# Graph attention over two steps: the second guess ahead of the tie passes, logits between the attention products, VectorE's slots in line

## The diff under test

Three things. In step 1's `keep`, the second guess for the next group (`early_probe`, and with it the wait for the first guess's probes) stands ahead of both tie passes (`share`), where it stood between them; step 0 makes one early guess and has nothing to move. On TensorE each pair of logit matmuls is issued behind one pass of the attention product, where all seven pairs stood behind the whole product; ScalarE's evictions follow the same order. VectorE's slots are written out in line, one after the other, where eight of them were a loop; the other engines keep their loop.

```diff
+        def slots_in_line(step_fn):
+
+            step_fn(-1, 1, False, False, True)
+            for g in range(GROUPS):
+                step_fn(g, g % 2, g > 0, True, g < GROUPS - 1)
+            step_fn(GROUPS, GROUPS % 2, True, False, False)
...
                         pe.wait_ge(kept_ready, per_tile(step, g - 1, a) + 1)
+                        if begin:
+                            pe.wait_ge(q_loaded[a], 32 * (GROUPS * step + g + 2))
                         for k in range(PASSES + 1):
...
                                 last.then_inc(pt_used, 1)
-
-                    def logits(a):
-                        pe.wait_ge(q_loaded[a], 32 * (GROUPS * step + g + 2))
-                        for k, (c, n) in enumerate(CHUNKS):
-                            i = (a * NC + k) % 2
-
-                            wait(pe, lg_copied, NC * per_tile(step, g + 1, a) + k - 1)
-                            pe.matmul(lg[i][:, 0:n], qh[a][:, :], kt[:, c:c + n], start=True, stop=False)
-                            pe.matmul(lg[i][:, 0:n], ql[a][:, :], kt[:, c:c + n], start=False, stop=True).then_inc(lg_done, 1)
+                                if begin:
+                                    logits(a, k - 1)
+
+                    def logits(a, k):
+                        c, n = CHUNKS[k]
+                        i = (a * NC + k) % 2
+
+                        wait(pe, lg_copied, NC * per_tile(step, g + 1, a) + k - 1)
+                        pe.matmul(lg[i][:, 0:n], qh[a][:, :], kt[:, c:c + n], start=True, stop=False)
+                        pe.matmul(lg[i][:, 0:n], ql[a][:, :], kt[:, c:c + n], start=False, stop=True).then_inc(lg_done, 1)
...
                             for k in range(PASSES):
                                 copy_bank(base + a * PASSES + k, (a * PASSES + k) % 2, min(BLOCKS, NT - k * BLOCKS))
+                                if begin and k >= 1:
+                                    copy_logits(a, k - 1)
...
                         if begin:
-
-                            for k, (c, n) in enumerate(CHUNKS):
...
+                            for k in range(NC - 1 if end else 0, NC):
+                                copy_logits(a, k)
...
                         else:
+                            if begin:
+                                for p in range(EARLY[step] - 1):
+                                    dve.wait_ge(probed, PROBE_PASSES * (rounds(step, g + 1) + p + 1))
+                                    together(early_probe(1 - par, p))
                             for a in range(TILES):
                                 share(a)
                                 dve.drain().then_inc(kept_ready, 1)
-                                if begin and a < EARLY[step] - 1:
-                                    dve.wait_ge(probed, PROBE_PASSES * (rounds(step, g + 1) + a + 1))
-                                    together(early_probe(1 - par, a))
...
-                slots(slot, dve)
+                slots_in_line(slot)
```

More of the change, by code:

```diff
@@ L468, in slot @@
                             attend(a)
-                        if begin:
-                            logits(a)
+                        elif begin:
+                            pe.wait_ge(q_loaded[a], 32 * (GROUPS * step + g + 2))
+                            for k in range(NC):
+                                logits(a, k)
                     if end:
@@ L605, in slot, with copy_logits @@
                                 graph(a, half)
+                    def copy_logits(a, k):
+                        c, n = CHUNKS[k]
+                        m = min(n, N - c)
+                        act.wait_ge(lg_done, NC * per_tile(step, g + 1, a) + k + 1)
+                        act.activation(es[a][:, c:c + m], lg[(a * NC + k) % 2][:, 0:m], ACT.Copy).then_inc(lg_copied, 1)
                     for a in range(TILES):
```

## The computation

```python
def _adj_from_feats(Xa, W1, W2, W3):
    logits = (Xa @ W1) @ W2 @ (Xa @ W3).T / TAU
    # per row: keep the largest entries up to 0.9 of the softmax mass
    # (nucleus, sort order breaks ties), softmax over what is kept
    ...
    return jax.nn.softmax(masked, axis=1)
S = S + eye(n)
Rf = S / clip(S.sum(axis=1, keepdims=True), 1e-12)
Rb = S / clip(S.sum(axis=0), 1e-12)[:, None]
Xf, Xb, Xa = X, X, X
for s in range(2):
    A = _adj_from_feats(Xa, W1, W2, W3)
    Xf = Rf @ Xf
    Xb = Rb @ Xb
    Xa = A @ Xa
    Z = Z + (Xf @ U1[s] + Xb @ U2[s] + Xa @ U3[s])
```

## The kernel as it stood

| | |
|---|---|
| median of 3 runs | 2721.86 us (2718.79 to 2722.99) |
| the profiled execution, its own time | 2721.55 us |
| its span | 2718.7 us |
| mean granted TensorE clock | 0.926 |
| TensorE busy | 2147.6 us (79%) |
| VectorE busy | 2045.1 us (75%) |
| ScalarE busy | 1254.9 us (46%) |
| the chain that ended last | TensorE 48%, VectorE 26%, ScalarE 9%, issue 9% |

### One profiled run, no edit

How to read it: one execution, slowest core, us unless ns; L and a number is a source line. 1 busy time by engine, 2 the same in 40 slices (tenths; PEclk the granted TensorE clock), 3 DMA queues, 4 the chain that set the end, 5 groups by cost and what they waited for, 6 DMA issues and landing times.

```text
span 2718.7 us, 31649 instructions
## 1 busy us (share of the span) xinstructions
PE 2147.6 (79%) x8542; PEld 1466.4 (54%) x8542; DVE 2045.1 (75%) x5740; ACT 1254.9 (46%) x1684; POOL 118.6 (4%) x171
## 2 busy tenths in 40 slices
PE   2759985899898989236897999595999999998755
PEld 1537764677676767123345556263565566566344
DVE  2387788787887878851588788888887888788873
ACT  3435442555445555004345665362555655654331
POOL 1010000000000000000000000000000000000001
PEclk9979997999999999668998999797999999999877
DMA  5344443344444441002220211111112111211100
GB/s 127 115 106 99 102 92 88 86 104 97 98 104 116 116 115 50 10 2 95 85 79 1 70 38 46 46 36 45 35 41 64 40 48 52 70 31 39 38 16 20
DMA packets 94430, 180.97 MB, mean 67 GB/s; under 512 B 8832, under 2 KB 54336, under 8 KB 94272
## 3 DMA queue, kind: packets, MB, share of 16 engines
q1 hardware_dynamic: 86784, 135.07, 16.5%
q0 software_dynamic: 7488, 44.31, 8.4%
HBM read 158.89 MB, written 20.45 MB: 66 GB/s over the span
## 4 chain that ended last, share of the span: by engine, by line
PE 48%; DVE 26%; ACT 9%; issue 9%; DVEq 4%; DMA 2%; SPq 0%; POOL 0%; ACTq 0%; POOLq 0%
PE ax L453 20%; PE sg L526 11%; DVE e L1147 5%; PE tr L433 5%; DVE w L996 3%; ACT e L625 3%; DVE found L1000 3%; PE lg L463 3%; DVE w L852 2%; PE op L498 2%; ACT pt L589 2%; ACT e L652 2%; PE op L506 1%; PE lg L464 1%; DVEq L777 1%
## 5 line engine op out<-in xcount | busy, mean ns | idle before, releaser
L526 PE MATMUL sg<-feat,slab 128*128 128x257 f32 (+1 forms) x2704 | 896.4, 488 | 44.5 <-DMA slab<-in_adjt 44.5
L526 PEld LDWEIGHTS sg<-feat,slab 128*128 128x128 f32 x2704 | 507.6, 190 | 420.8 <-issue 320.6
L670 ACT ACTIVATE junk<-e,minus_t 128x3327 bf16<-128x3327 f32 x144 | 442.2, 3071 | 265.2 <-DVE minus_t L845 217.7
L589 ACT ACTIVATE pt<-tr 128x512 f32<-128x512 f32 (+1 forms) x442 | 239.2, 558 | 667.1 <-PE tr L433 664.5
L433 PE MATMUL tr<-ident,e 128*128 128x128 f32 x1352 | 210.8, 284 | 259.2 <-DVEq L1165 171.5
L453 PE MATMUL ax<-xa,pt 128*128 128x256 f32 x1352 | 335.6, 395 | 86.6 <-ACT pt L589 86.6
L433 PEld LDWEIGHTS tr<-ident,e 128*128 128x128 f32 x1352 | 174.8, 147 | 301.3 <-DVEq L1165 129.1
L453 PE MATMUL ax<-feat,pt 128*128 128x256 f32 x1352 | 329.4, 389 | 6.3 <-ACT pt L589 6.3
L453 PEld LDWEIGHTS ax<-xa,pt 128*128 128x128 f32 x1352 | 254.8, 198 | 123.4 <-ACT pt L589 53.7
L852 DVE SCALAR_TENSOR_TENSOR w<-e,tx 128x3327 f32<-128x3327 f32 x84 | 309.6, 3686 | 7.6 <-issue 0.5
L453 PEld LDWEIGHTS ax<-feat,pt 128*128 128x128 f32 x1352 | 249.9, 194 | 42.4 <-ACT pt L589 8.4
(11 more groups left out here) (249 smaller groups left out, 1811.3 us busy)
## 6 DMA issues: line engine op xcount, KB each, us to landing
slab<-in_adjt SPq DMA_DIRECT2D x104, 448.0 KB, 3.4
xa<-in_adjt POOLq DMA_DIRECT2D x52, 832.0 KB, 8.7
slab<-in_adjt SPq DMA_DIRECT2D x104, 384.0 KB, 3.2
part_dram<-part SPq DMA_DIRECT2D x26, 256.0 KB, 4.0
part<-part_dram SPq DMA_DIRECT2D x26, 256.0 KB, 3.9
xa<-in_x SPq DMA_DIRECT2D x1, 3328.0 KB, 15.7
qh<-q_hi SPq DMA_DIRECT2D x52, 64.0 KB, 2.4
ql<-q_lo SPq DMA_DIRECT2D x52, 64.0 KB, 2.6
```

The costliest lines, as they stand in the source:

```text
L526: last = pe.matmul(dst, slab[p % 2][:, b, :], rhs, start=j == 0, stop=step == 0 and j == NT - 1)
L589: act.activation(pt[i][:, 0:blocks * P], tr[i][:, 0:blocks * P], ACT.Copy).then_inc(tr_copied, 1)
L670: act.activation(junk[:, 0:N], es[a][:, 0:N], fn, bias=minus_t[:, a:a + 1], accum_out=into[:, a:a + 1]).then_inc(probed, 1)
```

## Timing with the edit

Change in run time: -1.8%.

| | before | after |
|---|---|---|
| median | 2722.43 us (2718.79 to 2724.54, 4 runs) | 2673.11 us (2672.58 to 2674.16, 4 runs) |
| ratio | | 0.9823, 95% interval 0.9809 to 0.9836 |
| span of the profiled execution | 2718.7 us | 2670.9 us |
| step 0: start of the kernel to the last `keep` of the step | 1177.4 us | 1138.4 us |
| step 1: first to last `keep` | 1239.5 us | 1228.4 us |

The kernel is faster by 49 us (1.8%), where some 100 us were forecast. The last two lines are read from the starts of the full-width pass of `keep`, the first one of each group: step 0 gave the 39 us, step 1 only 11 us of the 66 us expected of it.

A forecast was written before the change was run, and what follows sets the result against it. It took VectorE and TensorE to bound step 1 by turns and TensorE step 0. Gains of 66 us (guess), 34 us (step 0's logits) and a few us (slots in line) summed to about -100 us: 2620 us, 2570 to 2680.

The forecast's parts named there:

- the 66 us expected of it: Step 1: gain from making the second guess ahead of both tie passes, 5.5 us in each of 12 slots.
- is in the count above: Step 1: interleaved logits help only slots TensorE bounds, with no gain added beyond the 66 us.
- the ping-pong: TensorE and ScalarE alternating on a tile's logits: 4.5 us for 2.8 us of work; interleaving saves 3.4 us a slot.
- The second guess: Step 1: made ahead of both tie passes, its probes start about 5.9 us earlier; 66 us over 12 slots.
- both waits: Step 1, waits tied to the second guess's probes: TensorE idles 14.70 us, VectorE 5.93 us; each shrinks about 5.9 us.
- The logits in step 0: Step 0: evictions hidden behind products by interleaving; most of 12 x 3.4 = 41 us comes off, put at 34 us.
- in step 0 the chain runs through TensorE in every slot: Step 0: premise that TensorE is on the chain in every slot, behind the 34 us for interleaved logits.
- The slots in line: VectorE's slots written in line: removes addresses taken from registers, worth a few us at most.
- The way to the other side: VectorE's new code late at branches: two more 5 us waits in each of 26 slots, 2880 us; slower 0.06.

## Looking back

### Why the prediction was wrong

**The main cause.** The change made the start of the attention product wait for the queries of the next group, and in step 1 that wait undid most of the gain. The loads stand in SyncE's order behind the store of the finished output, and that store behind VectorE's normalization and GpSimd's last six operations. In eight slots of step 1 TensorE's first transposes waited for that load, on the chain that ended last. Their idle time was 96.7 us, part of which TensorE would have spent waiting for VectorE's tie pass; what it cost shows in VectorE, which waited 2.3 to 3.6 us for the first logits in ten slots of step 1, 29.8 us in all, where it did not wait before. With the loads issued one slot earlier the kernel took 2642.06 us instead of 2673.11, and with step 1's logits put back behind the attention product 2644.02 us: 31 and 29 us, from two sides, and in neither kernel is one of those ten waits left. Together with the 49 us measured this makes some 80 us of the 100 us forecast. The other 20 us are about what GpSimd's operations cost that now run beside VectorE's: with two of three of them left out the kernel with early queries took another 21.4 us less.

**The step that failed.** The prediction said of the interleaving that in step 1 "it helps only the slots that TensorE bounds, and is in the count above". It priced the ping-pong that the interleaving removes, and not the wait that the diff moved with it, although the wait is one of the diff's own lines. The trace of before held the rest, here in one slot of step 1 (start, us, engine, line, operation):

```profile
1744.54 1.97 PE L433 MATMUL tr<-ident,e 128*128 128x128 f32 x8 [16.92 <-DVEq L1169]
...
1756.98 2.64 SPq L375 DMA_DIRECT2D out<-fin  x2
...
1760.41 0.38 SPq L347 DMA_DIRECT2D ql<-q_lo  x1
...
1776.27 0.58 PE L463 MATMUL lg<-kt,qh 128*128 128x512 f32 x1
```

The queries of tile 0 were loaded just after the output's store, the second half at 1760.41 us. The logits, which alone read them, came behind the whole product, at 1776.27 us. The median time of this load from issue to landing was 2.6 us, so it had some 13 us to spare in the old order. The transposes, at whose head the wait now stands, began at 1744.54 us, 16 us before that load was issued.

**The second guess: right mechanism, its size off.** "The probes start about 5.9 us earlier, and both waits shrink by that": VectorE's wait for the probes fell from 72.3 us to 1.6 us, and TensorE's for the evictions behind them from 92.9 us to 40.2 us with the guess moved alone. "5.5 us in each of 12 slots: 66 us": the move alone brought 40 us (2721.06 to 2681.05). Most of the rest is VectorE's chain of small operations behind that wait, which grew from 2.68 us to about 5.2 us, since GpSimd's operations on the finished tiles used to run while VectorE waited and now run beside it. With two of three of those operations left out of the kernel with early queries, the chain fell to about 3.4 us and the time by 21.4 us. The Trainium skill says under "SBUF — State Buffer", section "Who interferes with whom", that a VectorE instruction with two inputs in SBUF contends with a GpSimd instruction that reads SBUF, and that the port pair the two share is an exclusive lock. The trace agrees: all 77 two-input operations on 128x2 elements that began inside one of GpSimd's ended within 0.1 us behind its end, after up to 0.68 us where they take 0.16 us alone, and the eleven one-input `RECIPROCAL`s inside one took 0.17 us each.

**The logits in step 0: the sum about right, its parts not.** "I say 34 us": step 0 lost 39 us. But with VectorE's slots a loop again step 0 lost only 20 us, and the guess's move alone left step 0 as it was (1176.8 us against 1177.4). So the interleaving was worth about 20 us of the 34 there. The premise that "in step 0 the chain runs through TensorE in every slot" held for the kernel before, but not for long once the logits were interleaved. In the chain of waits from 500 to 1025 us, cut into seven stretches of 75 us, VectorE's instructions had been 13 us of a stretch at most; with the logits interleaved and the loop kept they are 42 to 44 us in four stretches and 17 us in the others.

**The slots in line.** "A few us at most", a price with no row under it: 14.7 us by putting the loop back, all of it in step 0 (18.8 us there, 3 us the other way in step 1). The loop's price was not the addresses: in step 0, every second slot of the loop, VectorE idled 4.3 to 4.5 us at the slot's first instruction and 4.9 to 5.3 us behind the window loop, against 1.2 to 1.3 us in most slots in line. These idle times add up to 22.6 us more in the loop than in line, which leaves nothing for the addresses. The trace ties them to the arrival of code: each of the nine long idle times before these two instructions in the kernel with the loop back has a DMA transfer of instructions inside it, done 1.4 to 1.8 us before VectorE went on, and none of the 29 short ones there has. The Trainium skill says under "Runtime: NRT & Kernel Launch", section "Instruction fetch mechanics", that a taken branch to code outside the window already fetched stalls for the fetch; the trace agrees as far as these transfers go, but its records do not name the engine whose code they bring, and no run changed the fetch alone.

**The way to the other side**, VectorE's new code arriving late at its branches in every slot, did not happen: the wait behind the window loop was 50.8 us in 26 times, against 53.0 us before. It happened in three slots of step 1, where this wait was 3.5 to 3.8 us and in the loop 1.9 us at most; whether this makes the 3 us that step 1 lost in line is not shown.

**What stays open**: the parts add up only roughly, since the bound of a slot passes between VectorE and TensorE, and the slots in line without the interleaved logits were not measured. 40 us of the guess, 20 of step 0's logits and 15 of the slots in line, less 29 for step 1's logits, make 46 us against 49 measured.

### What to carry to other kernels

When work is pulled forward, carry its waits with it to the start of what now stands behind them, and follow each awaited load back through its queue's program order: a load behind a store is as late as that store's data. When a wait is removed, look at what ran during it on the engines that share something with the one that waited, since it will run beside the work that moves in. A loop of long slots on the bounding engine can be worth writing out even where its addresses cost nothing: look for idle time behind its branches, and for transfers of instructions in it.

### What the runs showed of the hardware that had not been expected

A two-input VectorE operation on 128x2 elements that takes 0.16 us alone takes 0.65 us beside a GpSimd `TENSOR_TENSOR` of 0.72 us, so a chain of fourteen small operations grew from 2.68 to 5.2 us. And VectorE's idle time behind the branches of a two-slot loop alternated in step 0 between 1.3 to 1.7 us and 4.3 to 5.3 us from slot to slot, the long ones each with an 8 KB transfer of instructions inside them.
